# A four-layer graph network on one core: the TensorE and VectorE loops of the attention and relation passes span six chunks in place of two

**Trace summary.** How to read it: one execution, slowest core, us unless ns; L and a number is a source line. 1 busy time by engine, 2 the same in 40 slices (tenths; PEclk the granted TensorE clock), 3 DMA queues, 4 the chain that set the end, 5 groups by cost and what they waited for, 6 DMA issues and landing times. The chain is left out here.

```text
span 26708.2 us, 418371 instructions
## 1 busy us (share of the span) xinstructions
PE 18140.7 (68%) x155012; PEld 14837.2 (56%) x155012; DVE 15649.4 (59%) x40197; ACT 1449.1 (5%) x3069; POOL 19130.4 (72%) x17828
## 2 busy tenths in 40 slices
PE   0788959999679996999939998898898922000000
PEld 0677734444368885877728888888888820000000
DVE  3688866666658885777736766767667624111111
ACT  0000000000000000000001111111111100000000
POOL 1777757777667775777746888888888863777776
PEclk9999969999879997999969999999999955555555
DMA  5222212222211111111112222222232234111111
GB/s 79 66 72 72 72 40 43 46 47 46 41 34 37 37 37 32 31 32 32 32 19 36 39 36 40 36 35 40 36 40 35 36 20 126 21 21 22 22 21 17
DMA packets 1707128, 1084.68 MB, mean 41 GB/s; under 512 B 1291531, under 2 KB 1565931, under 8 KB 1672139
## 3 DMA queue, kind: packets, MB, share of 16 engines
q0 software_dynamic: 934304, 199.11, 12.1%
q1 hardware_dynamic: 661867, 435.33, 6.9%
q10 hardware_dynamic: 110016, 437.07, 4.2%
HBM read 607.13 MB, written 462.62 MB: 40 GB/s over the span
## 5 line engine op out<-in xcount | busy, mean ns | idle before, releaser
L2018 POOL DMA_INDIRECT bysrc<-sheaf_e_toadd,sheaf_e_torow x3224 | 5176.6, 1606 | 1317.6 <-issue 765.0
L2257 PE MATMUL sheaf_e_found<-sheaf_e_parts,sheaf_e_lowhot 128*128 128x238 bf16 x46872 | 5282.8, 274 | 964.9 <-DVE sheaf_e_lowhot L2069 510.6
L867 PE MATMUL gat_e_found<-gat_e_parts,gat_e_lowhot 128*128 128x266 bf16 (+1 forms) x36456 | 5581.5, 316 | 412.2 <-DVE gat_e_rows L836 258.7
L940 POOL DMA_INDIRECT gat_e_rows<-att_t,gat_e_index x4712 | 4477.1, 950 | 1461.9 <-issue 1433.6
L2257 PEld LDWEIGHTS sheaf_e_found<-sheaf_e_parts,sheaf_e_lowhot 128*128 128x128 bf16 x46872 | 4690.8, 102 | 1402.1 <-issue 589.7
L690 POOL DMA_INDIRECT rgcn_e_rows<-rel_t,rgcn_e_index x4464 | 4222.0, 946 | 1489.1 <-issue 1357.5
L867 PEld LDWEIGHTS gat_e_found<-gat_e_parts,gat_e_lowhot 128*128 128x128 bf16 x36456 | 3591.0, 99 | 2402.2 <-DVE gat_e_rows L836 281.3
L1748 PEld LDWEIGHTS rgcn_e_found<-rgcn_e_parts,rgcn_e_lowhot 128*128 128x128 bf16 x41664 | 4071.5, 100 | 412.0 <-issue 327.6
L1748 PE MATMUL rgcn_e_found<-rgcn_e_parts,rgcn_e_lowhot 128*128 128x224 bf16 x41664 | 4269.0, 266 | 5.8 <-DVE rgcn_e_lowhot L1601 5.8
L690 POOL DMA_INDIRECT typed_e_rows<-typed_t,typed_e_index x3224 | 3043.2, 944 | 995.7 <-issue 982.2
L2609 DVE TENSOR_TENSOR typed_e_weightp<-typed_e_weight,typed_e_rows 128x52 f32<-128x52 f32 x62 | 17.0, 274 | 3533.1 <-DMA typed_e_rows<-typed_t,typed_e_index 3533.1
(11 more groups left out here) (457 smaller groups left out, 16762.1 us busy)
## 6 DMA issues: line engine op xcount, KB each, us to landing
sheaf_e_allsrc<-src_d ACTq DMA_DIRECT2D x62, 1664.0 KB
sumsatt<-gat_e_sums ACTq DMA_DIRECT2D x62, 1404.0 KB
gat_e_rows<-att_t,gat_e_index POOLq DMA_INDIRECT x4712
typed_t<-typed_p_y SPq DMA_DIRECT2D x98, 765.0 KB
rgcn_e_rows<-rel_t,rgcn_e_index POOLq DMA_INDIRECT x4464
sheaf_e_low<-low_d SPq DMA_DIRECT2D x62, 1152.0 KB
sumsatt<-gat_e_sums ACTq DMA_DIRECT2D x62, 1092.0 KB
rgcn_e_low<-low_d SPq DMA_DIRECT2D x124, 512.0 KB
```

The source lines that it names most:

```text
L867: last = pe.matmul(self.found_ps[n % 2][:, c, 0:self.width * NHI], hot[:, k, col * P:(col + 1) * P], self.table.column(part, k), start=par ...
L940: pool.indirect_dma_start(rows_t[a.k][:, j, :], None, table, rows(index[a.k][:, j:j + 1]))\
L2018: pool.indirect_dma_start(g.by_src[k][r], rows(to_row[k][:, j:j + 1]), to_add[k][:, j, 0:FD], None, compute_op=ALU.add).then_inc(summed[k] ...
L2257: last = pe.matmul(found_ps[n % 2][:, c, 0:W * NHI], hot[:, k, col * P:(col + 1) * P], short.column(part, k), start=part == 0 and k == 0, ...
```

**Old kernel.**

| what | value |
|---|---|
| median of 3 runs | 26733.78 us |
| profiled execution, own time | 26709.96 us |
| its span in the trace | 26708.2 us |
| TensorE matmul busy | 18140.7 us (68%), 155012 matmuls |
| VectorE busy | 15649.4 us (59%) |
| GpSimd busy | 19130.4 us (72%) |
| ScalarE busy | 1449.1 us (5%) |
| DMA over the span | 1084.68 MB, 41 GB/s |
| instruction queues of the DMA | q8 10.94 MB, q14 2.24 MB |
| first attention pass | about 800 to 3625 us |
| second attention pass | about 4040 to 7140 us |
| relation passes | about 7600 to 10403 us and 10670 to 13469 us |

**Computes.**

```python
x = x + gat(h, edge_index)      # two attention layers: 3 heads, then 1 head
x = x + rgcn(h, edge_index, edge_type_8)   # two relational layers, 8 relations
x = x + sheaf(h, edge_index)
x = x + typed(h, edge_attr_16, edge_type_90)
# attention: softmax over the edges that end in one node
out = segment_sum(h[src] * alpha[:, :, None], dst)
# relational: mean per relation, then a sum over destinations
msg = where(edge_type == r, x[src] @ W[r], 0)          # summed over r
agg = segment_sum(msg * norm[:, None], dst)
```

**Patch.** The body of the TensorE loop and of the VectorE loop in `attention_pass` and in `relation_pass` is written out three times, and the loop steps by three turns. Turns left over behind the last whole round are written out behind the loop: none on TensorE (30 turns, 10 rounds), two on VectorE (29 turns, 9 rounds and 2). The loops of GpSimd, ScalarE and SyncE and the later passes keep their form.

```diff
--- before.py
+++ after.py
@@ -37,6 +37,7 @@
 J = 52
 EP = 2 * J * -(-E // (P * 2 * J))
 NCH = EP // J
+ROUND = 3
 EROWS = P * EP
 XROWS = EROWS + NP
 NSUM = 4
@@ -1038,11 +1039,17 @@
                 turn(o, At(0, 1))
                 turn(o, At(1, 0))
                 base, per = o.n, 2 * (f.halves + 12 + (1 if kinds else 0))
-                with dve.Fori(1, NCH // 2 - 1) as i:
+                def pair(i):
                     o = Order(dve, dve_o, (i - 1) * per + base)
                     turn(o, At(i, 1))
                     turn(o, At(i + 1, 0))
                     assert o.n == per, (o.n, per)
+                whole = (NCH // 2 - 2) // ROUND * ROUND
+                with dve.Fori(1, 1 + whole, ROUND) as i:
+                    for d in range(ROUND):
+                        pair(i + d)
+                for i in range(1 + whole, NCH // 2 - 1):
+                    pair(i)
                 o = Order(dve, dve_o, (NCH // 2 - 2) * per + base)
                 turn(o, At(NCH // 2 - 1, 1), last=True)
                 turn(o, At(NCH // 2, 0), fetches=False)
@@ -1054,10 +1061,16 @@
                     f.find(pe, At(0, 0), n, first=True)
                 for n in range(f.halves):
                     f.find(pe, At(0, 1), n)
-                with pe.Fori(1, NCH // 2) as i:
+                def pair(i):
                     for k in range(2):
                         for n in range(f.halves):
                             f.find(pe, At(i, k), n)
+                whole = (NCH // 2 - 1) // ROUND * ROUND
+                with pe.Fori(1, 1 + whole, ROUND) as i:
+                    for d in range(ROUND):
+                        pair(i + d)
+                for i in range(1 + whole, NCH // 2):
+                    pair(i)
 
             @block.scalar
             def _(act):
@@ -1779,7 +1798,11 @@
                                                      start=False, stop=False)
                                 last.then_inc(hot_used[k], 1)
                 turn(0, begin=True)
-                with pe.Fori(1, NCH // 2) as i:
+                whole = (NCH // 2 - 1) // ROUND * ROUND
+                with pe.Fori(1, 1 + whole, ROUND) as i:
+                    for d in range(ROUND):
+                        turn(i + d)
+                for i in range(1 + whole, NCH // 2):
                     turn(i)
                 turn_rows(G_END - 1, NQ - 1)
                 apply_kinds(G_END - 2, NQ - 2)
```

**After the run.** New time over old: 1.0016, so close to no change.

The kernel with the change takes 26776.62 us, the median of 25 runs (26750.85 to 26807.49); the kernel before took 26732.7 us in 25 runs beside it (26703.2 to 26753.11). The ratio is 1.0016, with a 95% interval of 1.001 to 1.0023: the change makes the kernel slower by 44 us (27 to 62 by the interval).

What follows compares the result with a forecast made beforehand. GpSimd's row gather was taken to pace three of four changed passes, with TensorE finishing beside it in the second attention pass. Terms of +42 and +30 us summed to +72 us: 26,806 us, range 26,730 to 26,870.

Steps and rivals of the forecast that it cites:

- the likeliest of its three cases: Whole kernel: slower by over 0.2%, chance 0.64; the others were within 0.2%, 0.32, and faster by over 0.2%, 0.04.
- That the longer bodies would stop at their ends as the sheaf loop does: Changed loops: bodies of 1,512 to 2,220 matmuls stop TensorE 3.62 us, VectorE 5.22 us per taken branch, 9 and 8 a pass.
- That the branches saved are worth nothing: TensorE's loops: 30 branches become 10; each costs 0.208 us and hides behind queued matmuls, so the saving is near nothing.
- Second attention pass, +42 us forecast: TensorE, busy throughout, takes 9 stops of 3.6 to 5.2 us, 32 to 47 us, plus perhaps 5 for VectorE.
- The 5 us put down to VectorE: Second attention pass: VectorE's stops, against TensorE waits of 4.24 us per step, leave perhaps 5 us more.
- First relation pass, +30 us forecast: TensorE's 32 to 47 us and part of VectorE's 42 us exceed the 23 us spare by about 30 us.
- the 23 us: First relation pass: VectorE's 23.43 us wait for the last rows at the end, taken as spare time for stops.
- First attention and second relation pass, nothing forecast: Stops absorbed: in the first attention pass TensorE idles 50 us, VectorE 85 us of each 500; likewise second relation pass.

**Why the prediction was right, and where a term was off.**

The prediction was 26,806 us with a range of 26,730 to 26,870 us, slower. The kernel took 26776.62 us against 26732.7 us: slower by 44 us, where 72 had been forecast. The way and the range came out right, the likeliest of its three cases did not: it had given 0.64 to slower by over 0.2% and 0.32 to within 0.2%, and the ratio is 1.0016 (1.001 to 1.0023).

**The main cause.** TensorE's loop in the second attention pass now has a body so long (1,512 matmuls) that it is fetched anew at every taken branch, and each of its nine taken branches stops TensorE for 3.1 to 3.3 us in a pass in which it had been busy without a gap. After eight of the nine stops the granted clock was 0.50 for some microseconds. TensorE's stretch of that pass grew from 3074.4 to 3121.0 us. With this loop alone changed the kernel became slower by 34 us (ratio 1.0015), the stretch grew by 43.7 us and TensorE's instruction queue moved 13.11 MB in place of 10.94; with all of the change but this loop the kernel took as long as before (ratio 1.0, 0.999 to 1.0009) and the stretch was 3074.3 us; with this loop written out, with no branch, likewise (0.9999, 3074.5 us); with two turns a round and so 14 taken branches in place of 9 the kernel was slower by 74 us (1.0027).

**That the longer bodies would stop at their ends as the sheaf loop does: right.** The sheaf loop's branches took 5.245 us before the change; the changed loop's took 6.48 us in the second attention pass and 3.5 to 3.7 us in the other three. The Trainium skill, "Runtime: NRT & Kernel Launch", section "Instruction fetch mechanics", says that a taken branch outside the fetched window stalls and that straight code is fetched ahead; the loop with no stops when written out agrees. The same section of the Trainium skill gives TensorE room for 2048 instructions. A body of 1,008 matmuls has 2,016 instructions with its weight loads, and the trace shows 33 register instructions a round beside them; that lies just above this figure of the Trainium skill, an estimate, and this body was fetched anew.

**That the branches saved are worth nothing: nothing speaks against it.** With all of the change but the one harmful loop, and so with 20 fewer turns of each of the other loops, the kernel was 2.5 us faster, inside its interval. Twenty branches of 0.2 us are 4 us, too little to see there, and the longer bodies of that kernel may have cost as much.

**Second attention pass, +42 us forecast: +46.6 us measured.** The term was about right in size, in part by luck. It had been made of nine stops of 3.6 to 5.2 us, 32 to 47 us, the upper end being the sheaf loop's branch time, and of 5 us for VectorE's stops. Measured were 28.7 us of idle TensorE, less than the low end, since TensorE works on during the first half of a branch, and 16.3 us from the clock after the stops, which had not been thought of. The 5 us put down to VectorE are not borne out: with TensorE's loop alone the stretch grew by 43.7 us, 2.9 us less, with 28.4 us of stops and 13.4 us of slower rounds, so the 2.9 us lie in how often the clock fell.

**First relation pass, +30 us forecast: +4.4 us measured, and even these are not shown to come from the change.** This is the step that failed: it was 25.6 us too high, where the second attention pass was 4.6 us too low. The prediction put TensorE's stops (32 to 47 us) and part of VectorE's (42 us) on top of each other and took the 23 us for which VectorE waits for the last gathered rows as the only slack. The stops were smaller: TensorE's idle time with nothing to wait for but issue was 19.3 us in the whole pass. And the 23 us are no reserve that stops use up: the same wait was 23.4 us before and 22.9 us after (the last number of each line, the longest single wait).

```profile
PE rgcn_e_found L1767 <- issue: 19.3, 17, 2.6
```

```profile
DVE rgcn_e_rows L1673 <- DMA rgcn_e_rows<-rel_t,rgcn_e_index: 23.8, 2, 23.4
...
DVE rgcn_e_rows L1686 <- DMA rgcn_e_rows<-rel_t,rgcn_e_index: 54.3, 22, 22.9
```

GpSimd's row gather sets the length of the pass, as the prediction itself had said of three of the four passes. From the first gather's start to the last one's it took 2797.7 of the 2804.4 us before and 2802.0 of the 2808.8 us after, and it waited for VectorE for 9.1 us before and 11.6 us after. How long a run took for this pass goes mostly by the gather's own pace. Where one gather took 944 ns in the median, the pass took 2804.4 and 2805.6 us with the old loops and 2808.8 us with the new ones; where it took 947 ns, 2811.9 and 2812.8 us with the old loops and 2812.3 us with the new ones. Single traces do not tell 4 us from nothing here.

Where the stops went can be seen at the first round's end, in TensorE's and VectorE's lines after. The two wait for each other in this pass all the time, and this loop ended where VectorE had a long stretch of its own work:

```profile
8029.84 1.12 PE L1787 MATMUL rgcn_e_kindsp<-rgcn_ws,rgcn_e_hcol 64*128 64x512 f32 x2
8033.52 9.88 PE L1767 MATMUL rgcn_e_found<-rgcn_e_parts,rgcn_e_lowhot 128*128 128x224 bf16 x84 [2.56 <-issue]
...
8027.06 0.22 DVE L1648 COPY rgcn_e_miscp<-rgcn_e_extra 128x52 f32<-128x52 f32 x1
...
8031.56 3.62 DVE L1675 TENSOR_TENSOR rgcn_e_lo<-rgcn_e_miscp,rgcn_e_extra 128x3328 bf16<-128x3328 f32 x1
8035.11 2.80 DVE L1678 TENSOR_TENSOR rgcn_e_hi<-rgcn_e_miscp,rgcn_e_extra 128x2548 bf16<-128x2548 f32 x1
8037.82 0.68 DVE L1637 TENSOR_TENSOR rgcn_e_bykind<-rgcn_e_kindsp,rgcn_e_hot 128x512 f32<-128x512 f32 x1
```

TensorE stands 2.56 us and starts again at 8033.52 us; VectorE prepares the next chunk meanwhile, from 8027.06 to 8037.8 us, and then reads TensorE's result, made before the stop, with no idle time before it. VectorE's own branch at 8023.6 us took 63 ns and its sequencer went on only 3.3 us later, while the engine still had work in hand; no idle time of VectorE follows in these lines. Over 2,470 us of this pass the waits of the two engines for each other fell from 437.8 and 204.4 us (kernel before, view of the waits)

```profile
DVE rgcn_e_bykind L1624 <- PE rgcn_e_kindsp L1768: 437.8, 167, 5.7
...
PE rgcn_e_turnedp L1762 <- DVE rgcn_e_hrow L1617: 204.4, 56, 3.9
```

to 412.5 and 191.8 us after:

```profile
DVE rgcn_e_bykind L1637 <- PE rgcn_e_kindsp L1787: 412.5, 150, 6.3
...
PE rgcn_e_turnedp L1781 <- DVE rgcn_e_hrow L1630: 191.8, 55, 6.5
```

VectorE waited for TensorE 25.3 us less and TensorE for VectorE 12.6 us less, beside the 19.3 us of TensorE's stops. That the stops took the place of this waiting is read from these sums; no run tried it by itself.

**First attention and second relation pass, nothing forecast: nothing measured** (-1.1 and +1.7 us). In the first attention pass VectorE's stops can be seen (29.0 us in 10 idle times that the kernel before has not, "issue" ahead of `gat_e_picked`), but it waits less ahead of the operation that reads the gathered rows, in sum 270.9 us after and 286.4 us before over 2,720 us, and less for TensorE, 90.1 us and 108.1 us. The lines after:

```profile
DVE gat_e_e L976 <- issue: 163.9, 31, 6.7
DVE gat_e_e L976 <- DMA gat_e_rows<-att_t,gat_e_index: 107.0, 26, 6.3
...
DVE gat_e_picked L832 <- issue: 29.0, 10, 3.9
```

GpSimd's gathers pace that pass, and they never waited for it.

**What to carry to other kernels.**

Making a hardware loop's body longer saves branches of 0.2 us and may exchange the rest for branches of 3.5 to 6.5 us, once the body is fetched anew each round. On a TensorE that had been busy without a gap one of these cost 4.5 to 4.9 us, idle time and slower clock together. Read the branch's own duration and the bytes of the instruction queues before and after, and take the stop from the engine's idle time, not from the branch's duration. Where an engine is busy without a gap, keep the body short or write the loop out in full: bodies of 504 matmuls and the loop written out both took 3074 us here, bodies of 1,512 took 3118 to 3121 us and bodies of 1,008 took 3138 us. A body only just long enough to be fetched anew is worse than a longer one. Where the engine waits for others anyway, find out which engine sets the length of the pass before adding a stop to the sum; a wait at the end of a pass does not measure its slack.

**What the runs showed of the hardware that was not expected.**

- After eight of nine stops of 3.1 to 3.3 us the granted clock of TensorE was at 0.50 for 3 to 7 us, which added 16.3 us to the 28.7 us of the stops. After the first it stayed at 1.00. With this loop alone changed it stayed at 1.00 after the first two of nine, with two turns a round after the first five of 14.
- The same kind of branch took 6.48 us (median) in the second attention pass and 3.5 to 3.7 us in the other passes. In the second attention pass a store of 1,092 KB and the next loads run at that moment: the DMA engines were busy at 0.93 to 1.02 and moved 269 to 363 GB/s in the 4 us around the start of the third stop. In the relation pass two branches at a DMA share of 0.11 and 0.10 (8294 and 8556 us) took 3.8 and 3.5 us, and the one at a share of 0.47 (8028 us) took 4.9 us. Busy DMA engines and long branches come together; that the one slows the other was not tried.
